# One-hot rows of a graph layer: one instruction for 32 pairs instead of two for 16

## The edit

`UW`, the windows that one part of the one-hot rows serves, goes from 4 to 8. With it `UP`, the pairs of one instruction, goes from 16 to 32, and `GU`, the parts of a group, from 2 to 1. The two buffers keep their total size. VectorE waits once a group, for eight windows, and tells TensorE once a group.

```diff
 GW = 8
-UW = 4
+UW = 8
 UP = UW * WP
 GU = GW // UW
```

## The program it belongs to

```python
def _gcn(x, W, b, src, dst, norm):
    h = x @ W
    msg = h[src] * norm[:, None]
    out = jax.ops.segment_sum(msg, dst, num_segments=N)
    return out + b
...
norm = dis[src] * dis[dst]
h = jax.nn.relu(_gcn(x, W1, b1, src, dst, norm))   # layer 1
h = jax.nn.relu(_gcn(h, W2, b2, src, dst, norm))   # layer 2
return (x + h) * 0.5
```

## Where the time went without the edit

| | us |
|---|---|
| time, median of 3 runs | 1205.93 (1205.38 to 1206.0) |
| span of the profiled execution | 1226.5 |
| TensorE matmul busy | 1087.3 (89%) |
| VectorE busy | 721.1 (59%) |
| ScalarE busy | 603.0 (49%) |
| `st` instructions on VectorE, 196 | 243.4, mean 1242 ns |
| `mv` instructions on VectorE, 196 | 192.1, mean 980 ns |
| window matmuls, 3136 of 98 columns | 255.7 |
| evictions on ScalarE, 784 | 340.2, mean 499 ns |

### One profiled run, no edit

One profiled execution on the slowest core, in us unless ns is written; L12 is line 12 of the kernel. 1 busy time (PEld: TensorE's weight loads), 2 busy tenths in 40 slices (PEclk: granted clock), 3 DMA queues, 4 the chain that ended last, 5 costly groups with the idle time before them and its releaser, 6 DMA issues. The chain is left out here.

```text
span 1226.5 us, 29959 instructions
## 1 busy us (share of the span) xinstructions
PE 1087.3 (89%) x9678; PEld 713.1 (58%) x9679; DVE 721.1 (59%) x1190; ACT 603.0 (49%) x1353; POOL 273.8 (22%) x195
## 2 busy tenths in 40 slices
PE   4777999985799999999999995479999999999995
PEld 3766998984666666666666652244444444444442
DVE  4433876644999999999999935612333332223323
ACT  3989125613788888888888842401122211221222
POOL 3745000435594222222232003100000000000000
PEclk9977999986799999999999997779999999999997
DMA  6975789840356555555555569967677777777710
GB/s 221 312 246 170 251 273 331 282 137 17 116 185 204 189 193 192 193 192 193 192 193 192 192 202 282 337 196 237 216 233 237 230 233 246 240 237 246 245 42 17
DMA packets 227114, 255.86 MB, mean 209 GB/s; under 512 B 14106, under 2 KB 192399, under 8 KB 226920
## 3 DMA queue, kind: packets, MB, share of 16 engines
q1 hardware_dynamic: 112244, 147.77, 37.8%
q10 hardware_dynamic: 109828, 96.49, 24.4%
q0 software_dynamic: 4976, 10.71, 2.8%
HBM read 164.95 MB, written 90.00 MB: 208 GB/s over the span
## 5 line engine op out<-in xcount | busy, mean ns | idle before, releaser
L977 ACT CAST adj_all<-win_p 128x392 f32 x784 | 340.2, 499 | 55.2 <-issue 33.2
L1027 PEld LDWEIGHTS win_p<-adj_all,st 128*128 128x128 f16 x3136 | 214.4, 101 | 145.6 <-ACT adj_all L977 30.4
L1027 PE MATMUL win_p<-adj_all,st 128*128 128x98 f16 x3136 | 255.7, 212 | 23.9 <-ACT adj_all L977 17.3
L926 DVE TENSOR_TENSOR st<-iota_lo,code 128x2048 f16 x196 | 243.4, 1242 | 15.9 <-ACT code L966 8.1
L1589 PE MATMUL dense_p_b<-adj_all,g_hi 128*128 128x512 f16 (+1 forms) x637 | 231.3, 371 | 18.4 <-issue 18.0
L743 PE MATMUL agg_p<-ahot,arows 128*64 128x64 f32 x3240 | 216.7, 232 | 32.4 <-issue 24.3
L1042 PE MATMUL dense_p<-adj_all,g_hi 128*128 128x448 f16 x686 | 240.6, 351 | 1.4 <-DVE total L937 0.7
L1042 PE MATMUL dense_p<-adj_all,g_lo 128*128 128x448 f16 x686 | 241.2, 352 | 0.0
L743 PEld LDWEIGHTS agg_p<-ahot,arows 128*64 128x64 f32 x3240 | 209.5, 147 | 39.9 <-issue 38.9
L1589 PE MATMUL dense_p_b<-adj_all,g_lo 128*128 128x512 f16 (+1 forms) x637 | 231.1, 371 | 0.0
L926 DVE TENSOR_TENSOR adj_all<-iota_mv,code 128x1568 f16 x196 | 192.1, 980 | 0.0
(11 more groups left out here) (189 smaller groups left out, 883.4 us busy)
## 6 DMA issues: line engine op xcount, KB each, us to landing
adj_d<-adj_all ACTq DMA_DIRECT2D x14, 5488.0 KB, 19.5
adj_all<-adj_d SPq DMA_DIRECT2D x11, 6272.0 KB, 23.5
arows<-in_edge_attr_dram SPq DMA_DIRECT2D x45, 960.0 KB
adj_all<-adj_d ACTq DMA_DIRECT2D x1, 6272.0 KB, 35.3
disb<-dis_d SPq DMA_DIRECT2D x24, 256.0 KB, 5.3
arows<-in_edge_attr_dram SPq DMA_DIRECT2D x9, 640.0 KB
h<-in_x_dram ACTq DMA_DIRECT2D x4, 768.0 KB
hT_d<-hT ACTq DMA_DIRECT2D x12, 256.0 KB, 5.7
```

Source lines behind the costliest of these rows:

```text
L926: ins = nc.vector.tensor_tensor(hot[:, bass.ds((b * BG + j) % 2, 1), u, :, :] .rearrange("p a w (n t) -> p (a w) n t", t=2), iota[:, :].re ...
L977: nc.scalar.copy(adj[:, bass.ds(b % 2, 1), :, bass.ds(j * GN + k * WN, WN)] .rearrange("p b h d -> p (b h) d"), win_p[:, k % 4, 0:WP * MV] ...
L1027: ins = nc.tensor.matmul(win_p[:, k % 4, 0:WP * MV] .rearrange("p (h c t) -> p h c t", c=WP, t=PN)[:, :, c, :], st[:, odd, k // UW, pair, ...
```

## On the chip

Change in run time: +1.8%.

The changed kernel takes 1225.69 us (median; 1225.45 to 1228.18) against 1205.66 us for the kernel before on the same chip: 20.0 us more, ratio 1.0179, 95% interval 1.0164 to 1.0194.

A forecast was written before the change was run, and what follows sets the result against it. TensorE was taken to bound the stage. Waits and GpSimd's disturbance, 0.8 to 1.1 us a block over 13 blocks, gave 10 to 14 us, plus about 1 us for the first group: 1218 us predicted, range 1207 to 1229.

The forecast's parts named there:

- TensorE sets the pace: One-hot stage: TensorE takes 4.10 us a group, VectorE 4.04, so making rows sooner cannot shorten the stage by itself.
- the merging saves: VectorE's row making: about 0.07 us saved for each of two instructions dropped, a group made in 3.90 us.
- TensorE's wait for rows: Coarse buffer hand-offs lose VectorE's lead: TensorE waits 0.05 to 0.15 us in about three groups of each block.
- the two semaphore hops: Signals between TensorE and VectorE around a buffer's refill, put at 0.1 to 0.15 us each.
- the 4.14 at which TensorE wants it: TensorE wants the refilled buffer 4.10 + 0.04 us after all eight windows of the group two before are built.
- the pair of instructions that GpSimd's work lengthens: VectorE's unit disturbed once a block, 2.67 us instead of 2.02; its 0.65 us, hidden before, comes through nearly whole.
- the first group: Start of the stage: all of its rows must be ready before TensorE begins, about 1 us more.
- The way to the other side: Merging saves more, hops are short, TensorE never waits: time stays at 1205 us; chances same 0.13, faster 0.07.

## Afterwards

### Why the prediction came out as it did

**What set the time.** The change lengthened the kernel from 1205.66 to 1225.69 us because it made both hand-offs of the one-hot rows coarse at once. VectorE may refill a buffer only when all eight windows built from it are finished, and TensorE may begin a group only when all 32 pairs are made. Each of the two buffers then goes round between the engines without overlap: 0.64 us from the last window to VectorE's start, 3.99 us of VectorE, 0.18 us to TensorE, 3.88 us of windows, 8.69 us for two groups where TensorE alone needs 8.19. Of the 0.64 us, 0.60 pass while VectorE runs three register operations between its wait and its instruction. With both waits made coarse and the short instructions kept, the kernel took 1233.39 us; with the late refill alone 1204.27 us and with the late start alone 1207.03 us, against 1204.32 us before. With the long instructions and a third buffer for `st` (and TensorE's loop unrolled for it) it took 1211.91 us, and its blocks 30.52 us as before the change, against 32.06 after it.

**Right: TensorE sets the pace, and rows made sooner do not shorten the stage.** Before the change it waited for no one-hot rows between 400 and 650 us. With the long instructions and a third buffer for `st`, TensorE again waits for none, between 300 and 700 us, and a block takes 30.52 us: as before the change, and no less.

**Right: the merging saves about 0.07 us for each instruction dropped, 3.90 us a group instead of 4.04.** The trace has `st` to `mv` 2.21 us apart and `mv` to the next `st` 1.70 where VectorE did not wait: 3.91. With four instructions a round of two groups took 8.83 us, with two 8.69, and the whole kernel 1233.39 against 1225.69 us. So the saving is real once VectorE is in the round; it gives back 7.7 us of a loss of about 29. The Trainium skill, "VectorE: DVE Perf Modes", section "The TRN2 errata — SBUF-src ops pay a fixed extra latency per instruction", lists 58 cycles at 0.96 GHz as the fixed part of such an instruction, and about 150 for the measured duration of a single copy: estimates of 0.06 and 0.16 us. The trace's 0.07 us saved is near the first, and the 0.14 us that the durations of before leave as their fixed part (1.21 us for 2048 elements, 0.96 for 1568) is near the second.

**Right in kind, wrong in size: TensorE's wait for rows.** The forecast put each of the two semaphore hops at 0.1 to 0.15 us, read from no row, and so a wait of 0.05 to 0.15 us in about three groups of a block. The hop from VectorE to TensorE is 0.18 us, but the one back is 0.64 us, measured from the modelled end of the last window's matmul to the start of `st`. Together 0.82 us against 0.2 to 0.3. What the forecast left out is not the semaphore, which VectorE acts on 0.03 us after it counts, but the 0.60 us of register operations that follow. Put into the forecast's sum, the refill would come 3.99 + 0.82 us behind the last window, 0.67 us after the 4.14 at which TensorE wants it. A round loses less, 0.50 us, as its windows take 3.88 us where 4.06 were reckoned (500.10 to 504.16 in the trace of before). With three such groups a block lost 1.53 us, where the waits were to cost 0.15 to 0.45. The trace of before had a place that gave a warning, where VectorE had waited for TensorE (timeline):

```profile
513.88 0.34 PE L1027 MATMUL win_p<-adj_all,st 128*128 128x98 f16 x4
...
514.59 1.23 DVE L926 TENSOR_TENSOR st<-iota_lo,code 128x2048 f16 x1 [0.82 <-PE win_p L1027]
```

The window ends at 514.22 and `st` starts 0.37 us later, with two register operations between. That is the second half of a group, whose wait has fewer such operations behind it than the first.

**Wrong: the pair of instructions that GpSimd's work lengthens.** Once a block, `st` and `mv` run longer while GpSimd works. This was to add nearly its whole 0.65 us to every block. In the trace after the change it is still there (`mv` 2.20 us at 508.79 instead of 1.78, 0.42 more), but by the trace this delays only the groups of one buffer, begun at 511.17 and 519.87. The groups of the other, begun at 506.66, 515.36 and 524.05, follow by 8.70 and 8.69 us with undisturbed instructions, and the last of them leads to the stop at the next block's border, which ends at 531.88. This is read from the trace; no run took the disturbance away.

**The sum.** 0.8 to 1.1 us a block over 13 blocks and 1 us for the first group gave 12 us. The traces' 20.6 us are 13 blocks of 1.53 us and 0.85 us for the first block, which has no products (35.00 us instead of 34.15 from its start to that of the next), so that term came about as forecast. That 1225.69 us lies within the range of 1207 to 1229 us is partly luck: a term was counted that did not come, 0.65 us a block, beside one that was too small by more than 1 us a block. The sum's own upper end, 14 and 1 us, gives 1221 us; only the wider range held the measured time.

**The way to the other side** was that the merging saves more and the hops are short. The merging saved what was read; the hops were not short.

The Trainium skill, "Perfetto Trace Analysis", section "Optimization Strategy", says that the same gap repeating on the engine that should be saturated can mean too little room for the next tile, by the count of buffers or the tiles' sizes. The trace agrees: TensorE's groups are 4.51 and 4.19 us apart in turn, and with a third buffer for `st` alone they are 4.09 again.

### What to carry to other kernels

Where two engines hand a double buffer back and forth, add up the round of one buffer: fill, hop, use, hop. Count in a hop the work that the waiting engine does between its wait and its instruction. Compare it with twice the busier engine's time for one; parts of a buffer that are freed and announced separately shorten that round, and an instruction that merges the parts gives this up. Coarse release or coarse announcement alone cost little here, 0 and 2.7 us, both together 29 us; and a hop should be read from a place where the engine really waited, not guessed. The three register operations span 0.55 us, more than the 0.50 us that a round lost; so an estimate from these rows is that having them done ahead of the wait would save most of the loss. No run shows it.

### What the runs showed of the hardware

- The hops differ: 0.18 us from the end of VectorE's instruction to TensorE's weight load, 0.64 us from the modelled end of TensorE's matmul to VectorE's start. Of the 0.64, the semaphore counts 0.01 us after the modelled end, VectorE's queue goes on 0.03 us later, and 0.60 us pass in its three register operations (0.22, 0.21 and 0.06 us and the gaps between them) until the instruction starts.
- TensorE's idle time is not what it loses: between 300 and 700 us the waits show 9.8 us for rows, in 35 waits, while the blocks of that stretch, 400 us or about 12.5 blocks of 32.06 us, lost some 19 us (12.5 x 1.53).
- With both waits coarse and short instructions, the waits put only 1.7 us of that stretch down to VectorE's rows and 25.5 us to ScalarE's evictions (16.7 before), although the edit touched no eviction: the releaser named is the last one inferred, and the edit has to tell.
- TensorE stood for 3.23 and 2.56 us in the two kernels whose loop is three times as long, waiting for nothing that the profile shows, where that loop started over. Their instruction queue moved 30 blocks of 16 KB from 400 to 700 us, the other kernels' none to three.
